# Splitting the first transfer of a streamed matrix product into two

### What does this kernel compute?

```python
h1 = relu(x @ W1.T + b1)      # x 512 x 12288, W1 256 x 12288
h2 = relu(h1 @ W2.T + b2)     # W2 32 x 256
out = h2 @ Wout.T + bout      # Wout 1 x 32
```

### What does the change do?

The first transfer becomes two on the same queue: W1 of tile 0 in rows of 1024 bytes, then x of tile 0 in rows of 2048 bytes, each with its own semaphore. ScalarE waits for W1 alone before it rounds it, and for x before its first block; VectorE waits for x after it has made the low part. The waits in `take` and all other transfers stay as they are.

```diff
-        tile0_landed = sem("tile0_landed")
+        w0_landed = sem("w0_landed")
+        x0_landed = sem("x0_landed")
...
-            sp.dma_start(landing[:, 0:H1 + NB], xw[0][:, 0:H1 + NB]).then_inc(tile0_landed, 16)
+            sp.dma_start(landing[:, 0:H1], xw[0][:, 0:H1]).then_inc(w0_landed, 16)
+            sp.dma_start(landing[:, H1:H1 + NB], xw[0][:, H1:H1 + NB]).then_inc(x0_landed, 16)
             sp.dma_start(raw[:, 0, NB:], xw[1][:, NB:]).then_inc(landed[0], 16)
...
             nc.vector.tensor_tensor(in_slot(w_lo, RING - 1, T - 1), raw_w0,
                                     in_slot(w_hi, RING - 1, T - 1).bitcast(F32), ALU.subtract)
-            dve.wait_ge(tile0_landed, 16)
+            dve.wait_ge(x0_landed, 16)
...
-            act.wait_ge(tile0_landed, 16)
+            act.wait_ge(w0_landed, 16)
             nc.scalar.activation(in_slot(w_hi, RING - 1, T - 1), raw_w0, ACT.Copy).then_inc(w_hi_ready, 1)
+            act.wait_ge(x0_landed, 16)
             for s in range(RING):
                 take(0, s, slots_reused=(s == RING - 1))
```

### Where does the old version spend its time?

The page is one execution under the profiler, slowest core; times in us unless marked ns, Lnnn a source line. Parts: engine busy times, 40 slices in busy tenths (PEclk is TensorE's granted clock), DMA queues, the critical chain, the costliest instruction groups (busy, mean ns, idle before and its releaser), DMA issues.

```text
span 100.1 us, 1570 instructions
## 1 busy us (share of the span) xinstructions
PE 95.0 (95%) x416; PEld 70.9 (71%) x416; DVE 72.6 (73%) x199; ACT 76.7 (77%) x101; POOL 0.2 (0%) x4
## 2 busy tenths in 40 slices
PE   5959999999999999999999999999999999999971
PEld 1327778777777777777777877777777787777830
DVE  1147877888777887788777778778877777878841
ACT  5158887898878887899878887888978887889720
POOL 0000000000000000000000000000000000000000
PEclk9999999999999999999999999999999999999999
DMA  2999999999999999999999999999999999995000
GB/s 38 417 433 431 431 420 427 420 424 431 416 427 424 424 424 424 420 427 424 420 431 416 424 431 420 427 416 424 427 424 424 420 424 431 420 419 224 0 0 7
DMA packets 4905, 37.81 MB, mean 378 GB/s; under 512 B 676, under 2 KB 680, under 8 KB 936
## 3 DMA queue, kind: packets, MB, share of 16 engines
q1 hardware_dynamic: 4904, 37.79, 90.7%
HBM read 37.79 MB, written 0.00 MB: 377 GB/s over the span
## 4 chain that ended last, share of the span: by engine, by line
PE 90%; DMA 5%; DVE 1%; ACT 1%; issue 0%; SPq 0%; ACTq 0%
PE h_ps L183 89%; DMA landing<-xw 5%; PE h_ps L196 1%; ACT h L307 1%; DVE x_r L239 0%; SPq L133 0%; PE y_ps L203 0%; DVE h L273 0%; DVE y L277 0%; ACTq L306 0%
## 5 line engine op out<-in xcount | busy, mean ns | idle before, releaser
L183 PE MATMUL h_ps<-x_r,w_lo 128*128 128x512 f32 x192 | 76.0, 396 | 1.1 <-DVE x_r L239 1.1
L183 PE MATMUL h_ps<-x_r,w_hi 128*128 128x512 f32 x192 | 75.5, 393 | 0.0
L239 DVE CAST x_r<-landing 128x512 fp32r<-128x512 f32 x96 | 37.9, 423 | 14.5 <-DMA landing<-xw 14.5
L183 PEld LDWEIGHTS h_ps<-x_r,w_lo 128*128 128x128 f32 x192 | 36.0, 187 | 16.0 <-DVE x_r L239 3.6
L301 ACT ACTIVATE low_copy<-landing 128x1536 bf16<-128x1536 uint16 x32 | 46.9, 1467 | 0.0
L242 DVE TENSOR_TENSOR w_lo<-landing,w_hi 128x256 fp32r<-128x256 f32 x96 | 37.8, 421 | 4.9 <-ACT w_hi L299 2.8
L183 PEld LDWEIGHTS h_ps<-x_r,w_hi 128*128 128x128 f32 x192 | 36.1, 188 | 5.6
L299 ACT ACTIVATE w_hi<-landing 128x768 fp32r<-128x768 f32 x32 | 27.1, 848 | 16.1 <-DMA landing<-xw 16.1
L301 ACT ACTIVATION_READ_ACCUMULATOR low_copy<-landing (+1 forms) x32 | 6.0, 187 | 0.0
L175 PE MATMUL h_ps<-zeros 128*128 128x512 bf16 x10 | 3.5, 517 | 0.0
L175 PEld LDWEIGHTS h_ps<-zeros 128*128 128x128 bf16 x10 | 1.3, 132 | 2.4 <-issue 2.1
(11 more groups left out here) (13 smaller groups left out, 2.0 us busy)
## 6 DMA issues: line engine op xcount, KB each, us to landing
landing<-xw SPq DMA_DIRECT2D x30, 1152.0 KB, 8.6
landing<-xw SPq DMA_DIRECT2D x1, 1024.0 KB, 8.4
landing<-xw SPq DMA_DIRECT2D x1, 896.0 KB, 4.9
landing<-xw SPq DMA_DIRECT2D x1, 384.0 KB, 3.3
held<-consts SPq DMA_DIRECT2D x1, 36.0 KB, 8.2
out<-y SPq DMA_DIRECT2D x1, 2.0 KB
```

Source lines behind the costliest of these rows:

```text
L183: last = nc.tensor.matmul(h1_ps[:, m, :], of_tile(w, s, t, m), x_r[:, s, t * NB:(t + 1) * NB], start=False, stop=False, skip_group_check=True)
L239: return nc.vector.tensor_copy(x_r[:, s, t * NB:(t + 1) * NB], raw_x(s, t, 1))
```

### How long did it take before?

| what | value |
|---|---|
| device time, median of 3 | 102.05 us (102.04 to 102.08) |
| the profiled execution: its own time, its span | 101.88 us, 100.1 us |
| granted TensorE clock | 0.999 |
| TensorE busy | 95.0 us (95%) |
| VectorE, ScalarE busy | 72.6 us, 76.7 us |
| chain that ended last, by engine | TensorE 90%, DMA 5% |
| DMA engines, slices 2 to 36 of 40 | 90% or more busy, 416 to 433 GB/s |
| DMA packets | 4905, 37.81 MB |
| issue to landing, median | 3.3 us (384 KB), 4.9 us (896 KB), 8.6 us (1152 KB) |

### What happened to the run time?

New time over old: 1.0057, so slower.

| what | before | after |
|---|---|---|
| device time, median | 102.04 us (101.99 to 102.08) | 102.67 us (102.47 to 102.72) |
| the profiled execution: time, span | 101.88 us, 100.1 us | 102.67 us, 100.9 us |
| granted TensorE clock | 0.999 | 0.996 |
| DMA packets | 4905 | 5049 |

The change makes the kernel slower: the ratio of times is 1.0057, with a 95% interval of 1.0042 to 1.0072.

What follows compares the result with a forecast made beforehand. The prediction took the transfers to bound the kernel where the change acts, with the stream full from its first byte. A hole of 0.17 us added to 102.05 us gave 102.22 us, range 101.98 to 102.42 us.

Steps and rivals of the forecast that it cites:

- W1 of tile 0 is off the chain: Head: ScalarE has W1 at 4.03 us, VectorE then idles 1.27 us; having W1 sooner only lengthens idle time.
- x of tile 0 can't be rounded before the rest lands: Head: `take` waits for the rest of block 1, so x of tile 0 is not rounded before that transfer.
- a shift of the stream moves every block: Whole stream: a hole delays every block and the first product equally; the 88.90 us run of products keeps its length.
- The hole behind W1: Start of stream: W1 holds the engines 0.31 us, issues stand 0.48 us apart, leaving about 0.17 us without data.
- the rival that smaller first packets start the stream sooner: Start of stream: whole run moves forward by up to a tenth of a microsecond, to 101.95 us; no separate chance given.
- The rival that rows of 1024 bytes move at half the rate: W1's transfer: slower packets fill the hole and the loss is 0.31 us; no separate chance given.
- x then covers more than the next issue needs: Behind W1: x holds the engines 0.61 us, so the rest of block 1 lands only about 0.17 us later.
- the sum: Whole kernel: 102.05 us before the change plus 0.17 us for the hole gives 102.22 us.
- the stream was taken as full from its first byte: Head: 427 GB/s between 4.03 and 6.18 us and 423 GB/s to block 2 were taken to hold from the start.

### Why the prediction had the direction, and missed the size

The main cause of the slowdown (102.04 to 102.67 us, ratio 1.0057) is that the split puts one more issue ahead of the rest of block 1 on SyncE's queue. That transfer, for which the first work on x waits, goes out at 1.68 us instead of 1.22 us, while the stream is still starting. Its first rows then go slowly (0.30 us above the median row, added up and averaged over the 16 DMA engines, for 0.00 us before the change), the engines drift apart, and the last of them finishes it 0.71 us later. The pair of runs that shows the part of the late issue: with the same three transfers and the same rows, but W1 on ScalarE's queue, so that the rest goes out at 1.22 us, the kernel takes 101.94 us (ratio 1.0000, 0.9990 to 1.0009); with the rest, and the issues behind it, held back by a wait so that it goes out at 1.68 us, it takes 103.95 us (1.0152, 1.0113 to 1.0191). Why the rows of a late transfer go slowly is not shown.

Point by point:

- That W1 of tile 0 is off the chain held. It was there 1.15 us earlier, and VectorE's idle time in front of the rest of block 1 grew from 1.27 to 3.14 us.
- That x of tile 0 can't be rounded before the rest lands held: `take`, which works off a block, waits for that transfer first.
- That a shift of the stream moves every block and leaves the run of products as long as it was held: 88.90 us became 88.96 us, and block 2 follows 2.78 us behind block 1.
- The hole behind W1, forecast at 0.17 us from the issue step of 0.48 us, is there: up to 3.25 us the engines stood without a row for 0.16 us more than before. But it did not set the loss. The first rows of the two short transfers were held up 0.18 us less than those of the single one, which gave as much back. So the rival that smaller first packets start the stream sooner was seen too (28 KB more in the first microsecond, 0.07 us at 424 GB/s), and was outweighed.
- The rival that rows of 1024 bytes move at half the rate did not come true: their median was 46 ns, and that of rows of 7168 bytes 272 ns, which is 0.84 of the rate.
- The step that failed is that x then covers more than the next issue needs, so that the hole is all that is lost. x did last that long: in the microsecond from 3.25 us on the engines were without a row for 0.01 us. But the rest, though its rows were there in time, went slowly. The stream moved 374 GB/s for 434 from 3.25 to 4.25 us, and rows of the rest took up to 889 ns, where 272 ns is the median and 276 ns was the longest before; that is the 0.30 us for which the sum had no term. All in all 184 KB, 0.43 us, were missing by 7.25 us, and not 0.17 us. With x put ahead of W1, where that reckoning has next to no hole (0.92 us of data against 0.94 us until the third issue), the kernel took 104.55 us, and the engines moved 101 GB/s in the microsecond behind both.
- The premise under it failed as well: the stream was taken as full from its first byte, by an average over the later part of the head. In its first microsecond it carried 163 GB/s before the change.
- The sum had no term for the engines' drift. They ended the rest of block 1 0.60 us apart before and 0.88 us apart after the change; on average they were 0.33 us later, and the last one, for which VectorE waits, 0.71 us. The Trainium skill, "DMA: Bandwidth & Descriptors", section "Why a DMA increments its semaphore by 16 and not by 1", says that the engines of a transfer finish independently and that only the full 16 means that all data has landed. The traces agree: VectorE starts on the rest of block 1 0.02 to 0.03 us behind the last of the 16, at 6.18 us behind 6.15 us before the change and at 6.89 us behind 6.87 us after it.
- So the time came out at 102.67 us, 0.25 us above the upper end of the range, with the right sign.

The same page, section "Issuing engines are not separate DMA queues", says that issuing from several engines at once saves only the sequencer's issue time, usually small next to the transfer. The kernel with W1 issued from ScalarE's queue agrees that this is what is saved, an issue step of 0.46 us, and shows its worth here: the whole loss of 0.6 us.

What stays open is why a late issue costs more behind two small transfers than behind one of 384 KB, and whether it always does. With a single first transfer and the rest held back to 1.68 us, six of ten executions have a ratio of 1.0016 (0.9999 to 1.0033), though the bytes ahead are the same; the other four took 103.74 to 104.95 us, as long as three kernels here that split the first transfer and issue the rest late (103.14 to 104.93 us), and there is no trace of them. In a traced execution of 101.97 us the first engine is done with the rest at 5.81 us, as in the kernel with W1 on ScalarE's queue and the rest held back (5.82 us); only the last engine differs, 6.16 against 8.28 us. The slow rows were seen, not explained. With the rest issued first and all three transfers on one queue, 0.3% of the time stays lost (1.0030, 1.0015 to 1.0044); the one traced execution points to the engines' drift, as block 32 comes 0.63 us later there.

### What carries over to other kernels?

At the head of a streamed kernel, an issue more ahead of the transfer that the first work waits for can cost more than the issue itself, even if the bytes are the same and the engines have work until then: look at what the later transfer waits for, not at how early the first piece lands. If a small piece must come sooner, issue it from another queue, so that the large one is handed over no later; that cost nothing here, though it gained nothing either. Reckon a saturated stream by its last DMA engine: what one of them lost at the start was hardly made up here (0.88 us apart at block 1, 0.86 us at block 32).

### What was not expected of the hardware?

- A delay of 0.46 us in one issue at the start of the stream moved its landing by anything from 0 to 2.1 us in the traced executions: x of block 1 is rounded at 6.18 us with one transfer ahead, at 8.30 us with two on two queues. In the second case two of the 16 DMA engines made the difference; the other fourteen were done by 6.31 us.
- Issues of 64 rows took 0.57 us, of 128 rows 0.42 us back to back, 0.33 us after a pause, and 0.58 us right behind two of 64 rows. From the first issue to the first row at an engine passed 1.04 us (0.74 to 1.78 us).
- With x ahead of W1, TensorE stood idle for 3.1 us ahead of its first real product at 8.54 us, and its clock fell to half in that time. Stretches and the run of products of that kernel (columns as before; then start, duration, what ran):

```profile
7.50:8.00 0.50, 0.00 (x0) 0.00 (x0) 0.00 (x0) 0.00 (x0) 0.00 (x0) 0.67 0.90 369
8.00:9.00 1.00, 0.46 (x1) 0.46 (x2) 0.77 (x3) 0.88 (x2) 0.00 (x0) 0.50 0.99 406
...
12.00:14.00 2.00, 2.00 (x6) 1.52 (x6) 1.43 (x5) 1.43 (x3) 0.00 (x0) 0.50 0.97 406
...
16.00:18.00 2.00, 2.00 (x10) 1.67 (x9) 1.41 (x5) 1.53 (x3) 0.00 (x0) 1.00 1.01 429
```

```profile
8.54 89.67 PE h_ps L185 x382
```

The granted clock is 0.50 (1.2 GHz) from 8 to 14 us, 0.88 on average from 14 to 16 us and 1.00 (2.4 GHz) from then on, and the run of products is 0.77 us longer than before the change. That makes its excess: 1.87 us for the later landing (8.05 for 6.18 us) and 0.77 us for the run are 2.64 of the 2.65 us between the profiled executions. In the kernel after the change TensorE was idle for 1.8 us at that place, and the clock was 1.00 in every stretch from 5 to 20 us. With W1 on ScalarE's queue and the rest issued late, TensorE was idle for 2.45 us, the clock was 0.50 from 10 to 12 us and between 0.7 and 0.8 in the stretches beside it, and the run of products was no longer than with the rest issued early (88.97 for 88.95 us); so a shorter time at half clock cost nothing there. That the longer one is what makes the run 0.77 us longer with x ahead of W1 is likely, but no run separates it.
